# The 42-row tail of an expert's down product as one product of 106 rows

## The edit

Before, the 42-row tail took three products per tile of 128 tokens: `ph` x high weights, `ph` x low weights, `pl` x high weights, each over 42 rows. Now the low part lies in rows 64 to 106 of `ph` itself, the expert's high down weights stand a second time in those rows, and one product over 106 rows gives high x high plus low x high; a second one over 42 rows gives high x low. VectorE writes the tail of `prod` to both places and makes the low part of the unit's two tiles in two instructions, the second one in place. The identity and the norm weights are those already kept from the joining stage, so that the expert stage loads neither and no engine waits for them.

```diff
--- before.py
+++ after.py
@@ -1708,10 +1708,10 @@
     STEPS = SLOTS * UNITS
     PER_SLOT = 2 * UNITS
     RB = 4
+    BOTH = 64 + MR
     with ExitStack() as ctx:
         m = Pool(nc, ctx)
-        ident = m.sb("ex_ident", [P, P])
-        ln2 = m.sb("ex_ln2", [P, KC])
+        ident, ln2 = keep.ident, keep.ln2
         rows = keep.rows + [m.sb(f"ex_rows{b}", [P, TT, RW]) for b in range(len(keep.rows), RB)]
         mine = m.sb("ex_mine", [P, TT, E])
         share = [m.sb(f"ex_share{b}", [P, TT]) for b in range(3)]
@@ -1726,7 +1726,6 @@
         ps_u = [m.bank(f"ex_ps_u{b}") for b in range(2)]
         ps_o = m.bank("ex_ps_o")
         ps_x = [m.bank(f"ex_ps_x{k}") for k in range(KC)]
-        loaded = m.sem("ex_loaded")
         blank = m.sem("ex_blank")
         rows_in = keep.rows_in
         mine_done = m.sem("ex_mine_done")
@@ -1753,10 +1752,6 @@
 
             return P if mt < MF else 64 + MR
 
-        def tall(mt):
-
-            return P if mt < MF else MR
-
         def up_weights(w, j):
 
             first, last = 2 * j, 2 * j + 1
@@ -1770,11 +1765,6 @@
         def two(tile):
 
             return tile[:].rearrange("p (t f) -> p t f", t=2)
-
-        @block.sync
-        def _(sp):
-            sp.dma_start(ident[:], io["ident"]).then_inc(loaded, 16)
-            sp.dma_start(ln2[:], io["ln2"]).then_inc(loaded, 16)
 
         @block.gpsimd
         def _(pool):
@@ -1858,15 +1848,17 @@
                         pe.wait_ge(out_done, TT * s)
                 for half in range(2):
                     mt = 2 * j + half
-                    n, at = tall(mt), KC * UPW + mt * C
+                    at = KC * UPW + mt * C
                     for it in range(TT):
-                        tok = slice(it * P, (it + 1) * P)
-                        last = products(pe, ps_o[:, it * C:(it + 1) * C], [(ph[u % 3][0:n, half, tok], pl[u % 3][0:n, half, tok])],
-                                        [(keep.wh[b][0:n, at:at + C], keep.wl[b][0:n, at:at + C])],
-                                        start=mt == 0 and it == 0, stop=mt == MT - 1, shared=True)
+                        tok, to = slice(it * P, (it + 1) * P), ps_o[:, it * C:(it + 1) * C]
+                        if mt < MF:
+                            last = products(pe, to, [(ph[u % 3][:, half, tok], pl[u % 3][:, half, tok])],
+                                            [(keep.wh[b][:, at:at + C], keep.wl[b][:, at:at + C])], start=mt == 0 and it == 0, stop=False, shared=True)
+                        else:
+                            pe.matmul(to, ph[u % 3][0:BOTH, half, tok], keep.wh[b][0:BOTH, at:at + C], start=False, stop=False, skip_group_check=True)
+                            last = pe.matmul(to, ph[u % 3][0:MR, half, tok], keep.wl[b][0:MR, at:at + C], start=False, stop=True, skip_group_check=True)
                 last.then_inc(down_done, 1)
 
-            pe.wait_ge(loaded, 32)
             turn(0)
             up(0)
             up(1)
@@ -1922,7 +1914,6 @@
                     act.activation(out[s % 2][:, it, :], ps_o[:, it * C:(it + 1) * C], ACT.Copy,
                                    scale=share[s % 3][:, it:it + 1]).then_inc(out_done, 1)
 
-            act.wait_ge(loaded, 32)
             act.wait_ge(blank, 2)
             split_rows(0)
             gate(0)
@@ -1964,13 +1955,19 @@
                     dve.tensor_tensor(prod[u % 2][:], silu[u % 2][:], two(ps_u[u % 2]), ALU.mult).then_inc(prod_done, 1)
                 else:
                     dve.tensor_tensor(prod[u % 2][:, 0, :], silu[u % 2][:, 0, :], ps_u[u % 2][:, 0:TOK], ALU.mult)
-                    dve.tensor_tensor(prod[u % 2][0:MR, 1, :], silu[u % 2][64:64 + MR, 1, :], ps_g[u % 2][64:64 + MR, TOK:2 * TOK],
-                                      ALU.mult).then_inc(prod_done, 1)
+                    for at in (0, 64):
+                        last = dve.tensor_tensor(prod[u % 2][at:at + MR, 1, :], silu[u % 2][64:BOTH, 1, :], ps_g[u % 2][64:BOTH, TOK:2 * TOK], ALU.mult)
+                    last.then_inc(prod_done, 1)
 
             def low_part(u):
 
                 dve.wait_ge(ph_done, u + 1)
-                dve.tensor_tensor(pl[u % 3][:], prod[u % 2][:], ph[u % 3][:].bitcast(F32), ALU.subtract).then_inc(pl_done, 1)
+                if 2 * (u % UNITS) + 1 < MF:
+                    dve.tensor_tensor(pl[u % 3][:], prod[u % 2][:], ph[u % 3][:].bitcast(F32), ALU.subtract).then_inc(pl_done, 1)
+                else:
+                    dve.tensor_tensor(pl[u % 3][:, 0, :], prod[u % 2][:, 0, :], ph[u % 3][:, 0, :].bitcast(F32), ALU.subtract)
+                    low = ph[u % 3][64:BOTH, 1, :]
+                    dve.tensor_tensor(low, prod[u % 2][64:BOTH, 1, :], low.bitcast(F32), ALU.subtract).then_inc(pl_done, 1)
 
             def split_weights(s, j):
 
@@ -2076,6 +2073,7 @@
     up[:, :, 2 * MF * P + 64:] = w3[:, MF * P:].transpose(0, 2, 1)
     down = np.zeros((E, MT * P, C), w2.dtype)
     down[:, :HID] = w2.transpose(0, 2, 1)
+    down[:, MF * P + 64:MF * P + 64 + MR] = w2[:, :, MF * P:].transpose(0, 2, 1)
     w_experts = np.zeros((E, P, EW), w1.dtype)
     for k in range(KC):
         w_experts[:, :, k * UPW:(k + 1) * UPW] = up[:, k * P:(k + 1) * P]
```

## What the kernel has to compute

```python
# C = 256 features, NE = 8 experts, TOPK = 2, HID = int(8 / 3 * 256) = 682
flat = _rmsnorm(x, ln2_w).reshape(-1, C)
probs = softmax(flat @ router_w.T)
tp, ti = top_k(probs, 2)              # normalised to weights[:, e]
for e in range(NE):
    hh = silu(flat @ w1[e].T) * (flat @ w3[e].T)      # tokens x 682
    out = out + weights[:, e:e + 1] * (hh @ w2[e].T)  # tokens x 256
return x + out
```

## The kernel as it stood

| what | value |
|---|---|
| time, median of 3 runs | 2578.12 us (2574.77 to 2579.98) |
| the profiled execution's own time | 2574.28 us |
| its span | 2572.5 us |
| TensorE busy in the span | 2271.2 us (88%) |
| VectorE busy | 2117.1 us (82%) |
| ScalarE busy | 1928.3 us (75%) |
| GpSimd busy | 402.6 us (16%) |
| mean granted TensorE clock | 0.946 |

### One profiled run, no edit

The page is one execution under the profiler, slowest core; times in us unless marked ns, Lnnn a source line. Parts: engine busy times, 40 slices in busy tenths (PEclk is TensorE's granted clock), DMA queues, the critical chain, the costliest instruction groups (busy, mean ns, idle before and its releaser), DMA issues. The chain is left out here.

```text
span 2572.5 us, 46373 instructions
## 1 busy us (share of the span) xinstructions
PE 2271.2 (88%) x17567; PEld 1943.9 (76%) x17567; DVE 2117.1 (82%) x3633; ACT 1928.3 (75%) x3308; POOL 402.6 (16%) x446
## 2 busy tenths in 40 slices
PE   6379999999999859599999999999974499999997
PEld 5379999999999848466666666666653399999997
DVE  4889999999999967588999988888758277777775
ACT  2589999999999635477888888888866267666674
POOL 0000000000000000100000000000117445554443
PEclk8789999999999979799999999999986699999999
DMA  6013233324312057640222121222123856666663
GB/s 157 2 50 76 54 72 79 67 55 95 66 45 55 9 163 208 172 121 17 85 84 85 43 85 43 85 85 93 46 77 105 229 177 214 214 205 198 202 210 98
DMA packets 110020, 271.78 MB, mean 106 GB/s; under 512 B 27808, under 2 KB 72864, under 8 KB 98016
## 3 DMA queue, kind: packets, MB, share of 16 engines
q0 software_dynamic: 33072, 153.41, 21.9%
q1 hardware_dynamic: 76720, 115.27, 14.7%
HBM read 218.66 MB, written 83.67 MB: 118 GB/s over the span
## 5 line engine op out<-in xcount | busy, mean ns | idle before, releaser
L530 ACT ACTIVATE ga_above<-ga_s1b,s 128x512 bf16<-128x512 f32 x1024 | 635.8, 709 | 39.4 <-DVE ga_pos L601 32.9
L507 PE MATMUL ga_acc<-ge,ga_pos 128*128 128x195 bf16 x4096 | 393.4, 249 | 75.9 <-DVE ga_pos L601 72.6
L1203 DVE TENSOR_REDUCE sa_mx<-sa_ps_n 128x1 f32<-128x512 f32 (+2 forms) x576 | 369.1, 645 | 106.1 <-PE sa_ps_n L1086 60.2
L507 PEld LDWEIGHTS ga_acc<-ge,ga_pos 128*128 128x128 bf16 x4096 | 352.6, 98 | 79.1 <-DVE ga_pos L601 74.6
L507 PE MATMUL ga_acc<-gf,ga_neg 128*128 128x195 bf16 x4096 | 393.7, 249 | 14.7 <-DVE ga_neg L607 14.6
L1187 ACT ACTIVATE sa_ps_s<-sa_ps_s 128x512 f32<-128x512 f32 (+1 forms) x576 | 316.3, 549 | 116.9 <-PE sa_ps_s L1107 93.6
L1226 DVE TENSOR_TENSOR sa_pl<-sa_ps_s,sa_ph 128x512 fp32r<-128x512 f32 (+1 forms) x576 | 365.0, 636 | 10.5 <-ACT sa_ph L1195 9.8
L507 PEld LDWEIGHTS ga_acc<-gf,ga_neg 128*128 128x128 bf16 x4096 | 349.3, 98 | 27.5 <-DVE ga_neg L607 24.3
L1195 ACT ACTIVATE sa_ph<-sa_ps_s 128x512 fp32r<-128x512 f32 (+1 forms) x576 | 323.6, 562 | 16.9
L601 DVE TENSOR_TENSOR ga_pos<-ga_above,edge 128x2048 bf16<-128x2048 bf16 x216 | 261.9, 1213 | 8.1 <-ACT ga_above L530 7.3
L607 DVE TENSOR_TENSOR ga_neg<-ga_pos,edge 128x2048 bf16<-128x2048 bf16 x216 | 261.8, 1212 | 0.0
(11 more groups left out here) (311 smaller groups left out, 4855.7 us busy)
## 6 DMA issues: line engine op xcount, KB each, us to landing
sorted_rows<-sa_zeros SPq DMA_DIRECT2D x16, 2120.0 KB, 7.6
edge<-adj POOLq DMA_DIRECT2D x27, 1024.0 KB, 8.0
ga_s1b<-s_rows SPq DMA_DIRECT2D x32, 256.0 KB, 4.5
sa_qa<-q_high SPq DMA_DIRECT2D x64, 128.0 KB, 3.3
ga_edge<-adj POOLq DMA_DIRECT2D x5, 1024.0 KB, 9.5
va<-pq_va SPq DMA_DIRECT2D x16, 260.0 KB, 5.4
gp_space<-x SPq DMA_DIRECT2D x8, 512.0 KB, 4.4
ga_out<-x SPq DMA_DIRECT2D x8, 512.0 KB, 4.1
```

Source lines behind the costliest of these rows:

```text
L507: last = pe.matmul(acc[h % 2][:, it * 512 + r * GW:it * 512 + (r + 1) * GW], mask[:, n % MASKS, j, it * P:(it + 1) * P], g[:, jt * H + h, ...
L530: last = act.activation(above[quad % ABOVES][:, j, :], s1b[:, h, :], ACT.Relu, bias=keep.s[:, QUAD * n + j, 0, h:h + 1])
L1203: dve.tensor_reduce(mx[n % 2][:, it, kc:kc + 1], ps_n[f % 2][:, 0:cols], AX.X, ALU.max).then_inc(part_max[f % 2], 1)
```

## On the chip

The edit hardly moved the run time (+0.25%).

The changed kernel takes 2582.94 us (median of 8 runs, 2580.86 to 2584.72), the kernel before 2577.46 us (8 runs, 2574.19 to 2579.98). The ratio is 1.0025 with a 95% interval of 1.0015 to 1.0034: a loss of about 6 us (5.5 by the medians, 6.4 by the ratio). The profiled execution has a span of 2580.5 us at a mean granted clock of 0.948. Single executions differ by some us, so the trace is read slot by slot here, not by its span.

What follows compares the result with a forecast made beforehand. TensorE was taken to set the expert stage's pace. Saving 9.2 us of products against 12 to 16 us of added height changes, with no other effect, gave 3 to 7 us lost: 2583.5 us expected, range 2572 to 2588.

Steps and rivals of the forecast that it cites:

- two products fewer per slot: At each slot's down-product tail: one product less for each of two token tiles, saving 0.235 us per slot, 9.2 us in all.
- two more changes between tall and short products: In each slot's tail: one more exit and entry, about 0.15 to 0.20 us each, costing 12 to 16 us in all.
- The step that TensorE sets the pace: Expert stage: TensorE, busy 98.09 of 100 us, sets the pace, so tail gains or losses show 39 times, once per slot.
- The size of a change: In the tail's TensorE order: each added exit or entry between 106-row and 42-row products costs about 0.15 to 0.20 us.
- VectorE's added work: Per slot: one more 0.42 us tail multiply and a split low part, some 0.6 us inside VectorE's idle quarter, no effect.
- The dropped loads: Expert stage start: up to 2 us earlier, but the 6.23 us wait for gathered rows swallows it.
- The strongest objection: In the tail: the break belongs to something other than height, full 9.2 us saved, 2569 us; chance of faster 0.18.
- the break on the way out of the last short product: Behind the last 42-row tail product: the next load starts after 0.21 us instead of 0.118.

## Review

### Why the prediction was right, and where its terms were off

The prediction said 2583.5 us, a net loss of 3 to 7 us: two products fewer per slot save 9.2 us in all, two more changes between tall and short products cost 12 to 16. The measured time is 2582.94 us, a loss of about 6 us.

**The main cause is shown.** The changed kernel lost because each slot's tail alternates between products of 106 and of 42 rows, and each change between them adds about 0.2 us (a break) to TensorE's order: the steps are 0.31 to 0.32 us where a product otherwise steps by 0.118. The kernel before had its six short products in one group. The changed one has two products fewer, 2 x 0.118 = 0.236 us per slot, but one more change to short and one more back, 2 x 0.195 = 0.39 us. Net 0.15 us per slot, times 39 slots 6 us. With the same four products grouped by height the loss turned into a gain: 2567.85 us, a ratio of 0.9967 against 1.0025, 15 us by the order of the products alone. That is 39 times the two changes taken away. With the alternating order kept and all four products 106 rows tall the breaks were gone as well, at 2561.12 us.

The Trainium skill, "TensorEngine Tiling (Array Packing)", section "Key Properties", states that "Mode switching requires drain", and its section "Available Configurations" lists 128, 64 and 32 rows as the modes. The traces agree if a product of 42 rows runs in the 64-row mode and one of 65 or 106 rows in the 128-row mode, which no trace here states: products of 65 and 128 rows, and of 106 and 128, follow one another without a break, and products of 42 and 106 do not. The cost of 0.195 us is measured here.

**The step that TensorE sets the pace** held for the tail, where the change acts, but not for the whole slot: for 4.40 us behind the tail ScalarE and VectorE set it, as said below. The distance of one slot's transposes to the next slot's (mean of 18 slots in the middle of the stage), and 39 times its difference from the kernel before, beside the measured difference (from the ratio):

| kernel | slot, us | 39 x difference | measured |
|---|---|---|---|
| before | 13.357 | | |
| changed | 13.514 | +6.1 | +6.4 (3.9 to 8.8) |
| changed, products grouped by height | 13.136 | -8.6 | -8.5 (-11.6 to -5.4) |
| before, tail over 128 rows | 13.156 | -7.8 | -7.5 (-10.6 to -4.4) |
| changed, both products over 106 rows | 12.940 | -16.3 | -14.7 (-18.5 to -10.6) |

**The size of a change** was given as 0.15 to 0.20 us, read from the group of short products in the trace of before, where the way in showed 0.20 us and the way out 0.09. It measured 0.195, at the upper end: from the last 128-row product to the transposes pass 1.27 us in the changed kernel and 0.88 with its products grouped, and half the difference is the mean of one change each way. With what the trace of before shows (0.29 for both) the net loss would have been about 2 us. The timeline of the loads shows how: TensorE starts the next load while a product runs, but across a change between tall and short the load starts only with its own product. That product starts 0.21 us after the one ahead instead of 0.118, and with its load not hidden it takes 0.1 us longer itself (listed as 0.38 us instead of 0.28).

**VectorE's added work has no visible effect**, as forecast. It is busy 316.88 us of the 400 between 2100 and 2500 us, before 300.84; over the whole execution it is 23.0 us more (2140.1 against 2117.1), 0.59 us per slot. The kernel with the grouped products holds all of that work and still took the time that its products alone forecast (about 2568 us). VectorE waits for ScalarE behind each tail, 2.7 us in the changed kernel and 3.1 before, so most of the added work comes out of that wait.

**The dropped loads give nothing**, as forecast. The stage's first transposes start 0.04 us after GpSimd's first fill, before 2.25 us after it; the wait for the gathered rows of slot 2 grew from 6.23 to 9.13 us. They arrive 33.4 us after that fill, before 33.0, and 33.1 with these loads dropped alone, where the ratio was 1.0002 (0.9993 to 1.0011).

**The strongest objection fell**: the objection was that the break belongs to something other than height so that the full 9.2 us are saved. With all tail products of the kernel before run over 128 rows and nothing else changed, the break was gone and 7.5 us were saved.

**What was mis-sized** is the break on the way out of the last short product, into the transposes, in the forecasts for two of the runs: they counted it as a cost, and it costs nothing. With the old tail run over 128 rows 7.5 us were saved where 11 to 13 were forecast; with both new tail products over 106 rows the time was 2561.12 us where 2556 was forecast. Behind the tail TensorE is not the one that sets the pace. ScalarE waits for the last tail product, writes its slot out, splits the next slot's rows and then the high part of its weights; VectorE adds the low part; only then can the next slot's first up products start. From the listed end of the last tail product to those up products pass 4.40 us in the kernel before, in the changed one and in all four others measured. TensorE's own work in that stretch is 0.13 us shorter with both products tall, and it idles that much longer (0.41 us instead of 0.28). That this chain is the cause is read from the times and the waits in the code; no run removed it. In the changed kernel the two added changes lie ahead of the last tail product's end and are paid in full, so the prediction's sum, which counted them alone, was not touched.

### What to carry to other kernels

Count the changes of contraction height in TensorE's order, not the products alone: here two products of 0.118 us saved per slot were outweighed by two changes of 0.195 us. Group short products together or pad them with zero rows, or with rows that add a harmless term, to the height of their neighbours: here grouping took the new tail to 0.9967 of the time before, padding took the old tail to 0.9971 with one line changed, and additional rows took the new tail to 0.9943. Ask also where in the loop the saved time lies: a saving on an engine that is 98% busy is lost in a stretch that a chain on other engines sets, as in the 4.40 us behind each tail. A head start at the beginning of a stage is worth nothing if the stage soon waits for a transfer whose queue does not start earlier.

### What the runs showed that had not been expected

The line between tall and short lies between 42 and 65 rows. The attention stage of the kernel before alternates products of 128 and 65 rows, and their loads stay hidden (timeline of TensorE, products and loads):

```profile
1500.69 0.39 PE L1106 MATMUL sa_ps_s<-sa_qa,sa_ks 128*128 128x512 f32 x1
1500.70 0.19 PEld L1107 LDWEIGHTS sa_ps_s<-sa_qb,sa_kb 65*128 65x128 f32 x1
1500.92 0.40 PE L1107 MATMUL sa_ps_s<-sa_qb,sa_kb 65*128 65x512 f32 x1
1500.93 0.19 PEld L1086 LDWEIGHTS sa_ps_n<-sa_ks,sa_qa 128*128 128x128 f32 x1
1501.16 0.39 PE L1086 MATMUL sa_ps_n<-sa_ks,sa_qa 128*128 128x512 f32 x1
```

The load for the 65-row product starts with the 128-row product, the next 128-row load with the 65-row product, and the steps are an even 0.23 to 0.24 us for 512 columns. No run here places the line more closely, and the 65-row case is one of 512 columns in another stage. And a short product is not cheaper for its fewer rows: grouped, 42 rows step by 0.118 us, as 128 do.
